# One gather of sixty-four fetched row by row from SyncE's queue, in loops of sixteen supertiles

**Profiler page.** The page is one execution under the profiler, slowest core; times in us unless marked ns, Lnnn a source line. Parts: engine busy times, 40 slices in busy tenths (PEclk is TensorE's granted clock), DMA queues, the critical chain, the costliest instruction groups (busy, mean ns, idle before and its releaser), DMA issues.

```text
span 8844.2 us, 80133 instructions
## 1 busy us (share of the span) xinstructions
PE 5346.1 (60%) x15268; PEld 2662.4 (30%) x15268; DVE 3576.9 (40%) x4605; ACT 1767.8 (20%) x2866; POOL 6569.7 (74%) x6572
## 2 busy tenths in 40 slices
PE   6767777767677776767523555555555555555551
PEld 3333333333333333333221222222222222222220
DVE  5444444444444444444462333333333333333333
ACT  2111111111111111111111222222222222222220
POOL 2777777777777777777787777777777777777777
PEclk9999999999999999999965555555555555555555
DMA  2222222222222222222212222222222222222221
GB/s 75 84 86 84 85 86 84 87 84 86 85 85 86 84 87 84 87 84 86 75 35 59 79 78 79 77 78 77 78 78 78 79 78 79 77 78 77 78 79 45
DMA packets 480577, 695.77 MB, mean 79 GB/s; under 512 B 147672, under 2 KB 149364, under 8 KB 480304
## 3 DMA queue, kind: packets, MB, share of 16 engines
q1 hardware_dynamic: 265390, 480.09, 16.0%
q0 software_dynamic: 214592, 215.35, 11.3%
q10 hardware_dynamic: 578, 0.13, 0.0%
HBM read 373.59 MB, written 321.09 MB: 79 GB/s over the span
## 4 chain that ended last, share of the span: by engine, by line
POOL 65%; issue 28%; DMA 3%; PE 3%; DVE 1%; POOLq 1%; ACT 0%; ACTq 0%; SPq 0%; DVEq 0%
POOL got_sb L402 60%; DMA got_sb<-node_table,idx_sb 3%; PE psum L614 2%; POOL agg_sb L415 2%; POOL agg_sb L430 1%; POOL first_rows L423 1%; PE psum L594 0%; POOLq L211 0%; PE psum L583 0%; DVE idx_sb L838 0%; DMA b2n_row<-in_b2n 0%; PE psum L610 0%; DVE h_sb L770 0%; DVE sq_sb L772 0%; POOLq L399 0%
## 5 line engine op out<-in xcount | busy, mean ns | idle before, releaser
L402 POOL DMA_INDIRECT got_sb<-node_table,idx_sb x6256 | 6183.1, 988 | 2139.9 <-issue 1963.2
L614 PE MATMUL psum<-ident,got_sb 128*128 128x128 f32 x3128 | 870.6, 434 | 2389.4 <-DMA got_sb<-node_table,idx_sb 2389.4
L614 PEld LDWEIGHTS psum<-ident,got_sb 128*128 128x128 f32 x3128 | 559.5, 217 | 3066.7 <-issue 1591.8
L639 PE MATMUL psum<-hid_sb,W2e_sb 128*128 128x512 f32 x782 | 811.3, 1141 | 603.4 <-DVE hid_sb L782 603.4
L968 DVE TENSOR_TENSOR_SCAN held_sb<-psum,held_sb,eT_sb 128x512 f32<-128x512 f32 x390 | 500.1, 1282 | 1045.9 <-ACT eT_sb L542 1045.9
L614 PE MATMUL psum<-ident,run_sb 128*128 128x128 f32 x3128 | 829.5, 421 | 2.1 <-DVE run_sb L987 2.1
L975 DVE TENSOR_TENSOR hid_sb<-held_sb,psum 128x512 f32<-128x512 f32 x391 | 268.7, 687 | 1353.1 <-PE psum L614 1353.1
L635 PE MATMUL psum<-attr_sb,W1e_sb 64*128 64x512 f32 x782 | 809.8, 1137 | 4.9 <-DMA attr_sb<-in_attr_streams 4.9
L487 ACT ACTIVATE rows_sb<-psum 128x512 f32<-128x512 f32 x782 | 459.9, 588 | 1590.0 <-PE psum L614 1590.0
L737 PE MATMUL psum<-act_sb,W_sb 128*128 128x512 f32 x782 | 748.6, 1061 | 0.1
L548 ACT ACTIVATE act_sb<-hid_sb 128x512 f32<-128x512 f32 x391 | 246.0, 629 | 2180.1 <-DVE hid_sb L975 2180.1
(11 more groups left out here) (125 smaller groups left out, 3905.0 us busy)
## 6 DMA issues: line engine op xcount, KB each, us to landing
scan_rows<-rows_sb SPq DMA_DIRECT2D x782, 256.0 KB, 2.1
got_sb<-node_table,idx_sb POOLq DMA_INDIRECT x6256, 2.4
first_rows<-zeros SPq DMA_DIRECT2D x391, 256.0 KB, 2.1
held_in<-first_rows SPq DMA_DIRECT2D x391, 256.0 KB, 2.7
attr_sb<-in_attr_streams SPq DMA_DIRECT2D x391, 128.0 KB, 2.6
seg_sb<-same_row SPq DMA_DIRECT2D x1564, 1.0 KB
node_table<-agg_sb SPq DMA_DIRECT2D x10, 560.0 KB
agg_sb<-scan_rows,last_idx POOLq DMA_INDIRECT x200, 2.8
```

The lines of the kernel that those rows point to most:

```text
L402: pool.indirect_dma_start(got_sb[k][:, (2 * j + s) * D:(2 * j + s + 1) * D], None, table, bass.IndirectOffsetOnAxis(ap=idx_sb[k][:, s * J ...
L614: last = pe.transpose(bank[b][:, j * P:(j + 1) * P], rows(j), ident[:, :])
L639: pe.matmul(bank[1][:, :], W2e_sb[:, :], hid_sb[:, :], start=True, stop=True).then_inc(e_mm, 1)
```

**Old kernel.**

| what | value |
| --- | --- |
| measured time, median of 3 | 8857.68 us (8855.76 to 8867.31) |
| span of the profiled execution | 8844.2 us |
| GpSimd busy | 6569.7 us (74%) |
| TensorE busy | 5346.1 us (60%) |
| VectorE busy | 3576.9 us (40%) |
| ScalarE busy | 1767.8 us (20%) |
| chain that ended last | POOL 65%, issue 28%, DMA 3%, PE 3% |
| bytes moved | 695.77 MB, mean 79 GB/s |

**Task.**

```python
# layer 0, h = relu(layernorm(x))
x_t = leaky(h @ W1n + b1n) @ W2n + b2n
e_t = leaky(edge_attr @ W1e + b1e) @ W2e + b2e
agg = segment_sum(x_t[src] * e_t * dp_scale, dst)
x = x + layernorm(h + agg * res_w) * gamma + beta
# layer 1, h = relu(layernorm(x))
f = concatenate([h[dst], h[src] - h[dst]])
m = relu(f @ W1 + b1) @ W2 + b2
x = x + segment_max(m, dst)      # 0 where a node has no edge
```

**Modification.** The last of the eight gathers is left out in two supertiles of every sixteen (numbers 7 and 15 of a round; number 7 of the first round keeps it). Its 128 rows are fetched by 128 transfers of one row of 256 bytes each on SyncE's queue, sixteen in each supertile, whose DRAM addresses come from registers that are read from a small index tile in SBUF. These supertiles have gather buffers of their own. The index rows are cut out on the host as one more input, `hw_src`, and loaded once for eight supertiles. All engines' loops get a body of sixteen supertiles; the first round and the last one with its seven further supertiles stand outside. The second layer is changed in the same way.

```diff
+U = 16
+ROWS_PER_STEP = 16
...
+    FULL, TAIL = ST // U, ST % U
+    X_AT = (U // 2 - 1, U - 1)
+    PLAIN_ODD = [m for m in range(1, U, 2) if m not in X_AT]
+    assert 2 * ROWS_PER_STEP * (U // 2) == 2 * P and TAIL <= X_AT[0] and FULL >= 3
...
+        got_x = [sb(f"got_x{i}", [P, J * 2 * D]) for i in range(2)]
+        row_idx = [sb(f"row_idx{i}", [1, P], I32) for i in range(2)]
...
         def supertiles(eng, body):
 
-            body(0, 0, 0)
-            body(1, 0, 1)
-            with eng.Fori(1, ST // 2) as i:
-                body(i * 2, i, 0)
-                body(i * 2 + 1, i, 1)
-            body(ST - 1, ST // 2, 0, True)
+            for m in range(U):
+                body(m, m // 2, m % 2, 0, m)
+            with eng.Fori(1, FULL - 1) as i:
+                for m in range(U):
+                    body(i * U + m, i * (U // 2) + m // 2, m % 2, i, m)
+            for t in range(U * (FULL - 1), ST):
+                body(t, t // 2, t % 2, t // U, t % U, t == ST - 1)
+
+        def by_rows(i, m):
+
+            return m in X_AT and (m == X_AT[1] or since(i, 1))
+
+        def gathered_into(k, m):
+            return got_x[X_AT.index(m)] if m in X_AT else got_sb[k]
+
+        def gather_landed(landed, landed_x, k, m):
+            return landed_x[X_AT.index(m)] if m in X_AT else landed[k]
+
+        def gather_count(u, k, i, m):
+
+            if m == X_AT[0]:
+                return i * ((HT - 1) * 16) + HT * 16
+            if m == X_AT[1]:
+                return i * ((HT - 1) * 16) + (HT - 1) * 16
+            if k:
+                return i * (len(PLAIN_ODD) * HT * 16) + (PLAIN_ODD.index(m) + 1) * HT * 16
+            return u * (HT * 16) + HT * 16
+
+        def rows_count(i, m):
+
+            return i * (P // 2 * 16) + (P // 2 * 16 if m == X_AT[1] else 0)
...
+            def fetch_row_idx(i, b, landed):
+                sp.dma_start(row_idx[b][:, :], hw_src[bass.ds(i * 2 + b, 1), :]).then_inc(landed[b], 16)
+
+            def fetch_rows(t, i, m, table, idx_landed, landed):
+
+                b = 1 if m < U // 2 else 0
+                target = i if b else i + 1
+                if isinstance(i, int) and target * U + X_AT[b] >= ST:
+                    return
+                q = m % (U // 2)
+                if q == 0:
+                    sp.wait_ge(idx_landed[b], i * 16 + 16)
+                    sp.nop(nofuse=True)
+                _, vals = nc.values_load_multi_w_load_instructions(
+                    row_idx[b][0:1, q * ROWS_PER_STEP:(q + 1) * ROWS_PER_STEP], engines=[mybir.EngineType.SP],
+                    min_val=0, max_val=N - 1, skip_runtime_bounds_check_because="an edge's source is a node")
+                for r in range(ROWS_PER_STEP):
+                    p = q * ROWS_PER_STEP + r
+                    sp.dma_start(got_x[b][p:p + 1, (HT - 1) * D:HT * D], table[bass.ds(vals[r], 1), :]).then_inc(landed[b][p * 2 // P], 16)
+                if q == U // 2 - 1:
+                    nb, ni = 1 - b, i if b else i + 1
+                    ntarget = ni if nb else ni + 1
+                    if not isinstance(i, int) or ntarget * U + X_AT[nb] < ST:
+                        fetch_row_idx(ntarget, nb, idx_landed)
+
+            def step0(t, u, k, i, m, last=False):
+                if not isinstance(t, int) or t + 2 < ST:
+                    load(t + 2, u + 1, k)
+                fetch_rows(t, i, m, node_table, row_idx_in, rows_in)
+                store(t, u, k)
+
             load(0, 0, 0)
             load(1, 0, 1)
-            load(2, 1, 0)
-            store(0, 0, 0)
-            with sp.Fori(1, ST // 2) as i:
-                load(i * 2 + 1, i, 1)
-                store(i * 2 - 1, i - 1, 1)
-                load(i * 2 + 2, i + 1, 0)
-                store(i * 2, i, 0)
-            store(ST - 2, ST // 2 - 1, 1)
-            store(ST - 1, ST // 2, 0)
-
+            fetch_row_idx(0, 1, row_idx_in)
+            sp.wait_ge(table_stored, 32 * NCH)
+            supertiles(sp, step0)
...
-            def gather(table, ready, used, landed, t, k):
+            def gather(table, ready, used, landed, landed_x, t, k, i, m):
                 pool.wait_ge(ready, t + 1)
                 if since(t, 2):
                     pool.wait_ge(used, t - 1)
                 pool.nop(nofuse=True)
-                for j in range(J):
-                    for s in range(2):
-                        pool.indirect_dma_start(
-                            got_sb[k][:, (2 * j + s) * D:(2 * j + s + 1) * D], None, table,
-                            bass.IndirectOffsetOnAxis(ap=idx_sb[k][:, s * J + j:s * J + j + 1].bitcast(U32), axis=0)
-                        ).then_inc(landed[k], 16)
-
-            supertiles(pool, lambda t, u, k, last=False: gather(node_table, idx_ready, xT_done, got_in, t, k))
+                for c in range(HT - 1 if by_rows(i, m) else HT):
+                    j, s = c // 2, c % 2
+                    pool.indirect_dma_start(
+                        gathered_into(k, m)[:, c * D:(c + 1) * D], None, table,
+                        bass.IndirectOffsetOnAxis(ap=idx_sb[k][:, s * J + j:s * J + j + 1].bitcast(U32), axis=0)
+                    ).then_inc(gather_landed(landed, landed_x, k, m), 16)
+
+            supertiles(pool, lambda t, u, k, i, m, last=False: gather(node_table, idx_ready, xT_done, got_in, got_x_in, t, k, i, m))
...
-            def gathered(k):
-                return lambda j: got_sb[k][:, j * P:(j + 1) * P]
+            def gathered(k, m):
+                return lambda j: gathered_into(k, m)[:, j * P:(j + 1) * P]
+
+            def gather_done(landed, landed_x, landed_rows, u, k, i, m):
+                pe.wait_ge(gather_landed(landed, landed_x, k, m), gather_count(u, k, i, m))
+                if by_rows(i, m):
+                    for half in range(2):
+                        pe.wait_ge(landed_rows[X_AT.index(m)][half], rows_count(i, m))
...
+    rounds = tiles // U
+    at = _np.arange(rounds)[:, None] * U + _np.array([U // 2 - 1, U - 1])[None, :]
+    hw_src = src[seam + at.reshape(-1, 1) * SC + _np.arange(P)[None, :] * J + J - 1]
```

More of the change, by code:

```diff
@@ L51, in build @@
 def build(nc, x, src_streams, dst, attr_streams, W1n, b1n, W2n, b2n, W1e, b1e, W2e, b2e,
-          res_w, dp_scale, gamma, beta, W1, b1, W2, b2, out):
+          res_w, dp_scale, gamma, beta, W1, b1, W2, b2, hw_src, out):
     N, D = x.shape
@@ L181, in build @@
         zeroed = sem("zeroed")
+        got_x_in, row_idx_in, rows_in = sems("got_x_in"), sems("row_idx_in"), [sems(f"rows_in{b}") for b in range(2)]
         hid_lin = sem("hid_lin")
@@ L195, in build @@
         seg1_in, held_rows_in, got1_in, stored1 = sems("seg1_in"), sems("held_rows_in"), sems("got1_in"), sems("stored1")
+        got1_x_in, row1_idx_in, rows1_in = sems("got1_x_in"), sems("row1_idx_in"), [sems(f"rows1_in{b}") for b in range(2)]
         m01_done, lim_done, aT_done, aT_ready, held_done = [sem(s) for s in ("m01_done", "lim_done", "aT_done", "aT_ready", "held_done")]
@@ L347, in store1, with step1 @@
                 sp.dma_start(tile_rows(scan_rows1, t), rows_sb[k][:, :]).then_inc(stored1[k], 16)
+            def step1(t, u, k, i, m, last=False):
+                if not isinstance(t, int) or t + 2 < ST:
+                    load1(t + 2, u + 1, k)
+                fetch_rows(t, i, m, node_table1, row1_idx_in, rows1_in)
+                store1(t, u, k)
             load1(0, 0, 0)
             load1(1, 0, 1)
[L351 to L359, removed]
+            fetch_row_idx(0, 1, row1_idx_in)
+            sp.wait_ge(table1_stored, 32 * NCH)
+            supertiles(sp, step1)
             sp.wait_ge(stored1[0], 16 * (ST // 2 + 1))
@@ L425, in _ @@
             pool.wait_ge(table1_stored, 32 * NCH)
-            supertiles(pool, lambda t, u, k, last=False: gather(node_table1, idx1_ready, bT_done, got1_in, t, k))
+            supertiles(pool, lambda t, u, k, i, m, last=False: gather(node_table1, idx1_ready, bT_done, got1_in, got1_x_in, t, k, i, m))
             pool.wait_ge(stored1[0], 16 * (ST // 2 + 1))
@@ L497, in edge_mlp, with layer0 @@
                 act.activation(eT_sb[:, :], bank[1][:, :], ACT.Identity, bias=b2e_sb[:, :]).then_inc(e_ready, 1)
-            def layer0(t, u, k, last=False):
+            def layer0(t, u, k, i, m, last=False):
                 if since(t, 1):
@@ L542, in a_copy, with layer1 @@
                 act.activation(aT_sb[:, :].rearrange("f (p j) -> f p j", j=J), edge_order(bank[4]), ACT.Copy).then_inc(aT_ready, 1)
-            def layer1(t, u, k, last=False):
+            def layer1(t, u, k, i, m, last=False):
                 act.wait_ge(pre_done, t + 1)
@@ L645, in back, with layer0 @@
                 transpose_rows(6, scanned(k)).then_inc(done, 1)
-            def layer0(t, u, k, last=False):
-                pe.wait_ge(got_in[k], u * (HT * 16) + HT * 16)
+            def layer0(t, u, k, i, m, last=False):
+                gather_done(got_in, got_x_in, rows_in, u, k, i, m)
                 if since(t, 2):
```

(9 more changed lines are left out.)

**Forecast.** GpSimd's gathers were taken to bound both loops; 94 gathers fewer at 1.25 us save 118 us, 8857.7 to 8740 us, with 5 us allowed for longer loops and later rows: 8745 us, range 8725 to 9350.

**Outcome.** Run time went up by 1.9%.

The changed kernel took 9027.52 us (median of four runs, 9023.93 to 9030.48) where the kernel before took 8859.61 us beside it: a ratio of 1.0189, 95% interval 1.0174 to 1.0203, 168 us more. The span of its profiled execution is 9028.7 us.

The account below looks back on a forecast made before the run.

Parts of the forecast that it names:

- GpSimd bounds the kernel before: In both supertile loops GpSimd's gathers follow one another with 0.3 us of issue between them, 1963.2 us over 6147.
- a gather taken off it is worth 1.25 us: On GpSimd, 1.25 of 1.263 us a gather in the second loop recur with each; 94 fewer save 118 us.
- sixteen rows take 5 to 7.4 us of SyncE: In each supertile, issuing sixteen one-row transfers with addresses takes 5 to 7.4 us, from 0.3 to 0.46 us each.
- the register reads would fit into what is left of 7.6 us: On SyncE, the unpriced register reads fit beside the rows in 7.6 us of slack a supertile; held slightly likelier than not.
- address arithmetic shorter than that of the two one-row transfers of the flags: Condition for SyncE's new work to fit its slack; the two flag transfers take 0.73 us together.
- SyncE setting the pace: Rival: rows with reads exceed SyncE's slack; 9720 us at 0.55 us a row, 9070 at 0.50; any slower outcome 0.44.
- the longer loops cost next to nothing: In both loops, longer bodies bring little by themselves; 5 us allowed for them and a later start of SyncE's rows.
- The pause at a jump: Milder loss: GpSimd stalls at each jump back of the longer loop, 44 jumps of 2 us, leaving 30 us of gain.
- nothing else would change GpSimd's pace: On GpSimd, nothing else comes into the place of the 94 gathers removed, so 118 us go.

**Why the prediction was wrong.**

The cause of the slower time is SyncE's queue. It has more to issue in a supertile than GpSimd takes for its gathers, so it sets the pace: 11.14 us a supertile in the first loop and 10.36 us in the second, against 10.8 and 10.1 before. Two runs show it from both sides. With the sixteen addresses read and worked out once for eight supertiles, and as many row transfers kept, the kernel took 8613.5 us beside 8847.7 for the kernel before. With all rows fetched and GpSimd doing all its gathers again, it took 9028.4 us beside 8848.5, like the changed kernel.

The terms, from GpSimd's side and then SyncE's, all beside a kernel before of about 8848 us. The last two rows are estimates:

| step | kernel time, us | difference |
| --- | --- | --- |
| kernel before | 8847.7 | |
| loops of 16 on all engines | 8824.4 | -24 |
| two further gather buffers with their own semaphores | 8723.0 | -101 |
| 94 gathers leave GpSimd, SyncE fast enough | 8613.5 | -110 |
| SyncE's reads and addresses as in the change, without pauses at its jumps | 8851 | +238 |
| with the pauses (1.0189 x 8847.7) | 9015 | +164 |

The row of 8851 us comes from the run with half of SyncE's jumps, 8912.4 us, less the 61 us that its twenty jumps still cost. So the work of each supertile hid all that was gained, and the pauses at the jumps made the kernel slower than before.

- That GpSimd bounds the kernel before, and that a gather taken off it is worth 1.25 us: right. 94 x 1.25 = 118 us were forecast, 110 were measured once SyncE was out of the way.
- That sixteen rows take 5 to 7.4 us of SyncE: right, 6.4 to 6.9 us. A row has a pitch of 0.41 us, 0.23 of it the issue itself and the rest register instructions.
- That the register reads would fit into what is left of 7.6 us: wrong, and this is the step that failed first. The read of sixteen registers with its surroundings takes about 1.45 us, so the new work is 7.8 to 8.3 us. The condition for a fit was address arithmetic shorter than that of the two one-row transfers of the flags; it came out about the same, 0.18 us between two rows and 0.19 us between the two flags. The prediction had named the reads as its open term, put the chance of a fit at slightly over one half, and forecast the side that did not come. Its rival, SyncE setting the pace, gave 9070 us at 0.50 us for a row with its read (by its own 7.7 us of slack the sum gives 9092 us). The measured cost is (6.4 + 1.45) / 16 = 0.49 to 0.52 us, and the time is 9027.5 us. That the two are so near is partly luck, as the rival has no pauses at SyncE's jumps in it.
- That the longer loops cost next to nothing: wrong for SyncE, and the second step that failed. Its body now has 1068 instructions in layer 0 and 1022 in layer 1, and at each of 21 jumps a layer it stands still, which costs 3.5 us in layer 0 and 4.8 us in layer 1. The pause at a jump was looked for on GpSimd, which has none (0.2 us), and not on the engine that was near its limit. With 10 jumps in place of 21 the kernel took 8912.4 us, 103 us less than the estimate for the change on the same chip. By the two costs above all jumps are 21 x 3.5 + 21 x 4.8 = 174 us, about the net loss of 168 us.
- That nothing else would change GpSimd's pace: wrong, to the kernel's good. The loops and buffers gave 125 us that neither the sum nor a rival had, and all of it was hidden as well, since SyncE had taken over.

The run that made SyncE fast enough left out the reads and the address arithmetic together, 1.4 and 1.3 us a supertile. That leaving out seven reads of eight alone would do is likely, as SyncE's usual step, 10.9 us in layer 0 and 10.0 us in layer 1 on average, less 1.3 us is below the 10.5 and 9.8 us that GpSimd took there; but this is an estimate, and no run shows it.

TensorE's granted clock in the first loop fell from 1.00 to 0.59 (1.00 is 2.4 GHz, and 1.2 GHz is the lower level). It isn't the cause. With half of the rows it was 0.51 there, and the kernel took 8711.4 us, less than before; four executions of that kernel with mean granted clocks of 0.545, 0.539, 0.776 and 0.776 lay within 1.8 us of one another.

The Trainium skill, page "Runtime: NRT & Kernel Launch", section "Instruction fetch mechanics", says that most engines hold 512 instructions in two pages, and that a taken branch whose target isn't in them has to fetch it first. By that, a body well under 512 instructions jumps without a fetch and a longer one has to wait for one. The traces agree: between branch and next instruction SyncE took 0.2 us with bodies of 37 and 275 instructions, and 2.7 to 3.2 us (medians of a layer) with 672, 830, 1068 and 2134. That the pause is such a fetch is the Trainium skill's account. The traces show where it falls, and that the packets which carry instructions on queue 14 were 9 in the kernel before, 40 in the runs with bodies of 275, and 373 to 491 in those with 672 and more. The same section gives about 200 ns for each register that a load of registers reads; the read from SBUF here is 1172 ns for sixteen, 73 ns each, and the measurement decides.

**What to carry to other kernels.**

Work that is moved from a busy engine to an idle queue has to fit into that queue's own step: add up its issue slots, register reads and address arithmetic against the wait that it has in one step, and leave it unmade, or smaller, where a term of that sum has no price and the rest fills the slack. Count the instructions of a long loop body on each engine: unrolling that costs one engine nothing may give another a pause at each jump. When a change brings two things, buffers and a schedule, run each alone, as one may hide the gain of the other.

**What the runs showed of the hardware that was not expected.**

- GpSimd paused 1.9 to 2.0 us in place of 0.3 once in every 112 gathers, the first time behind the 113th of each layer: 54 times, 89 us. It did so with loop bodies of 2 and of 16 supertiles, whenever all gathers went to two buffers with a semaphore each. With two more buffers and semaphores no pause over 0.3 us was left, with the same 6256 gathers.
- SyncE's jump back took 0.2 us with a body of 275 instructions and about 3 us with one of 672 or more. In layer 1 of the changed kernel a second pause of 1.7 us followed four instructions later; with the body doubled it was not there. TensorE jumped back in the changed kernel without a pause, with a body of 837 instructions.
- A one-row transfer of 256 bytes keeps SyncE's queue for 0.41 us with a new address and 0.32 us with one already worked out (6.38 and 5.05 us for sixteen). It showed as about two packets: the packets on queue 1 rose by 24252, from 265390 to 289642, for 12032 rows and 94 index rows.
